# Values steps of two key tiles (three in the halves), and the group mean of the whole tails taken by VectorE

### Which function is being tuned?

```python
attn = jnp.einsum('bkhd,bnhd->bhkn', q, kmat) / DH
attn = jnp.where(full_mask[:, None, None, :], attn, -jnp.inf)
attn = jax.nn.softmax(attn.astype(jnp.float32), axis=-1).astype(q.dtype)
attn_out = jnp.einsum('bhkn,bnhd->bkhd', attn, v).reshape(b, k_len, H)
attn_out = attn_out @ out_w + out_b + residual
out = rmsnorm(attn_out, postnorm_w)
out = jax.nn.gelu(out @ mlp_w1 + mlp_b1) @ mlp_w2 + mlp_b2
...
_, out = jax.lax.scan(step, s0, rkvw)
out = jnp.moveaxis(out, 0, 1).reshape(b, l, e)
og = out.reshape(b, l, h, s_)
m = og.mean(-1, keepdims=True)
va = ((og - m) ** 2).mean(-1, keepdims=True)
og = ((og - m) / jnp.sqrt(va + 1e-05)).reshape(b, l, e) * gn_w + gn_b
x1 = x + og * g @ Wo.T
```

### Which lines change?

The `pv` step takes two key tiles in the whole sequences (four units of probabilities) and three in the halves, with the same six buffers; in the whole sequences the second `exp` step of a pair comes behind the `pv` step of the pair before. The waits are counted accordingly. In the whole tails `ojT` only transposes, multiplying by the identity; VectorE sums each group of 8 in PSUM and takes the mean away as it writes `SXr`, and ScalarE squares `SXr` (`gsq`) for the variance. The halves keep the matrices, under the name `ojc`. The merge table is a new one; of it the first and last lines are shown.

```diff
--- before.py
+++ after.py
@@ -41,7 +41,9 @@
 SET_BEFORE = (None, None, 0, 1, 1)
 REGION_BEFORE = (None, 0, 1, 2, 2)
 PE_V = (3, 4)
-WHOLE_PV = HALVED * QUADS * STAGES
+HALF_STAGES = STAGES // 2
+WHOLE_PV = HALVED * QUADS * HALF_STAGES
+WHOLE_UNITS = HALVED * QUADS * STAGES * 2
 WHOLE_OT = HALVED * QUADS
 ST_BANKS = 2
 UNIT_BANKS = 3
@@ -77,7 +79,7 @@
         ("add_k", "-"), ("add_r", "-"), ("td1", "A"), ("maag", "A"), ("k", "A"), ("td2", "A"), ("decay", "-"),
         ("mix_g", "D"), ("add_g", "-"), ("r", "A"), ("kv1", "-"), ("kv0", "-"), ("ruk", "-"), ("scan00", "-"),
         ("rs00", "-"), ("g", "D"), ("scan01", "-"), ("rs01", "-"), ("scan10", "-"), ("rs10", "-"), ("diag", "D"),
-        ("scan11", "-"), ("rs11", "-"), ("gate", "-"), ("wkv", "A"), ("ojT", "A"), ("gated", "-"), ("gvar", "-"), ("groot", "-"), ("gout", "-"),
+        ("scan11", "-"), ("rs11", "-"), ("gate", "-"), ("wkv", "A"), ("ojT", "D"), ("gsq", "-"), ("gated", "-"), ("gvar", "-"), ("groot", "-"), ("gout", "-"),
         ("ogT", "A"), ("wo", "D"), ("stat2", "-"), ("root2", "-"), ("z3", "-"), ("xcT", "A"), ("sx2", "-"),
         ("xk", "-"), ("kk", "A"), ("xr", "-"), ("rr", "A"), ("fv", "D"), ("out", "-"))
 HALF_SCAN = (("vk00", "D"), ("scan00", "-"), ("vk01", "D"), ("scan01", "-"), ("rs00", "-"), ("vk10", "D"), ("scan10", "-"),
@@ -85,6 +87,7 @@
 TAIL_V = tuple(e for e in TAIL if e[0] not in ("up2", "up3", "kv0", "kv1") and e[0][:4] != "scan" and e[0][:2] != "rs")
 _r = [n for n, _ in TAIL_V].index("r") + 1
 TAIL_V = TAIL_V[:_r] + HALF_SCAN + TAIL_V[_r:]
+TAIL_V = tuple(("ojc", "A") if e[0] == "ojT" else e for e in TAIL_V if e[0] != "gsq")
 _r = [n for n, _ in TAIL_V].index("diag") + 1
 TAIL_V = TAIL_V[:_r] + (("rs11", "-"),) + TAIL_V[_r:]
 TAIL_NAMES = {n for n, _ in TAIL + TAIL_V}
@@ -92,6 +95,7 @@
 VP = ("vp0", "vp1", "vp2")
 PLACED = tuple((f"st{h}{piece}", "AD"[piece]) for h in (0, 2, 1, 3) for piece in range(2))
 READS_LAST = {n: who for n, who in TAIL if who in "AD"}
+READS_LAST["ojc"] = "A"
 READS_LAST.update({n: "D" for n in KQ + ("oq", "vb", "mix_v", "mix_w", "mix_k", "mix_r") + tuple(n for n, _ in HALF_SCAN if n[0] == "v")}, **{n: "A" for n in VP + ("m",)}, **dict(PLACED))
 
 
@@ -100,14 +104,30 @@
 
 def ot_of(p):
 
-    return p // STAGES if p < WHOLE_PV else WHOLE_OT + (p - WHOLE_PV) // (STAGES // 2)
+    return p // HALF_STAGES if p < WHOLE_PV else WHOLE_OT + (p - WHOLE_PV) // 2
+
+
+def exps_of(p):
+
+    return 2 if p < WHOLE_PV else HALF_STAGES
 
 
 def exp_units(p, i):
 
     if p < WHOLE_PV:
-        return [(2 * p + u, p % STAGES, (2 * u, 2 * u + 1)) for u in range(2)]
-    return [(2 * p + i, 2 * ((p - WHOLE_PV) % (STAGES // 2)) + i, range(4))]
+        return [(4 * p + 2 * i + u, 2 * (p % HALF_STAGES) + i, (2 * u, 2 * u + 1)) for u in range(2)]
+    n = HALF_STAGES * (p - WHOLE_PV) + i
+    return [(WHOLE_UNITS + n, n % STAGES, range(4))]
+
+
+def units_through(p):
+
+    return 4 * (p + 1) if p < WHOLE_PV else WHOLE_UNITS + HALF_STAGES * (p - WHOLE_PV + 1)
+
+
+def pv_of(n):
+
+    return n // 4 if n < WHOLE_UNITS else WHOLE_PV + (n - WHOLE_UNITS) // HALF_STAGES
 
 
 def quad_of(o):
@@ -149,14 +169,16 @@
 
 def exp_stream():
     out = []
-    for p in range(WHOLE_PV + QT * QUADS * STAGES // 2):
-        steps = 1 if p < WHOLE_PV else 2
-        out += [("exp", p, i) for i in range(steps)]
+    for p in range(WHOLE_PV + QT * QUADS * 2):
+        late = p < WHOLE_PV
+        out += [("exp", p, i) for i in range(exps_of(p) - late)]
         if p:
             out.append(("pv", p - 1))
         o = ot_of(p)
         if p and o != ot_of(p - 1) and o % 2 == 0:
             out.append(("unit", "oq", o // 2 - 1))
+        if late:
+            out.append(("exp", p, 1))
     return out + [("pv", p), ("unit", "oq", o // 2)]
 
 
@@ -164,19 +186,18 @@
     return [({"-": "post", "2": "pair"}.get(who, "unit"), n, b) for n, who in (TAIL_V if b in PE_V else TAIL)]
 
 
-ORDER = ("k5 q s q k q2 v m q m q m2 s m3 q m q m4 v m8 s2 m3 x m2 v m v m x m k2 m v m x2 m2 x2 m x2 m x m2 x2 m k3 x "
...
-         "43")
+ORDER = ("s k5 q2 k q3 m q m2 v s m2 q m2 q m5 v m v m2 s x m6 k2 v m x m k2 x2 m2 k s x v x m3 x m k m x m2 0 m2 x m "
...
+         "4 3 2 3 43 2 4 3 43 2 45 32 2 4 3 4 2 32 22 42 33 4 3 4 3 43 32 2 4 32 4 3 43 2 4 32 42")
 
 
 def schedule():
@@ -323,6 +344,7 @@
                 self.mixed = {k: mixes[:, m] for m, k in enumerate("vkwr")}
                 self.mixed["g"] = self.Zf
                 self.stat, self.mv, self.ss, self.rstd = (k[i][:, a0:a1] for k in (stat_, mv_, ss_, rstd_))
+                self.gsum = gtmp_[i][:, a0 * H:a1 * H]
                 self.gvar, self.gtmp, self.grstd = (k[i][:, a0 * H:a1 * H] for k in (gvar_, gtmp_, grstd_))
 
             def state(self, c, lo, hi):
@@ -386,7 +408,7 @@
         v_out, v_in = sem("v_out"), [sem(f"v_in{c}") for c in range(C)]
         out_done = [sem(f"out_done{i}") for i in range(2)]
         names = ("xob xb sq rr1 rs1 z st1 mv1 rr2 rs2 z2 c0 sx xin mix_v mix_k mix_w mix_r mix_g "
-                 "wd ruk th wg bg kv0 kv1 sc00 sc01 sc10 sc11 p00 p01 p10 p11 gq gv ge gr gt gw gg "
+                 "wd ruk th wg bg kv0 kv1 sc00 sc01 sc10 sc11 p00 p01 p10 p11 gs gq gv ge gr gt gw gg "
                  "st2 mv2 rr3 rs3 z3 c1 sx2 xk xr kk fo kx0 kx1 ks0 ks1").split()
         did = {n: sem(f"did_{n}") for n in names}
 
@@ -594,8 +616,8 @@
                             pe.wait_ge(v_ones, 1)
                     if first and o:
                         pe.wait_ge(oT_taken, o)
-                    pe.wait_ge(exp_done, 2 * p + 2)
-                    units = [u for i in range(1 if n_q == TQ else 2) for u in exp_units(p, i)]
+                    pe.wait_ge(exp_done, units_through(p))
+                    units = [u for i in range(exps_of(p)) for u in exp_units(p, i)]
                     for n, nt, heads in units:
                         moving = probs[n % UNITS_P][:].rearrange("p a n -> p (a n)")
                         for k, j in enumerate(heads):
@@ -787,7 +809,20 @@
                                               X.PR[c][:, 4 * jj + j4, :], start=c == 0, stop=c == C - 1)
                         last.then_inc(unit_ready, 1)
                     elif name == "ojT":
-                        if b == 0:
+                        taken(pe, "diag", b)
+                        taken(pe, "wkv", b)
+                        bk = claim(name, b)
+                        for a in range(X.qt):
+                            for c in range(C):
+                                at = a * E + c * P
+                                mm(bk[:, at:at + P], X.VT[:, c, a * P:(a + 1) * P], ident[:], start=c == 0, stop=False)
+                            by_head = bk[:, a * E:(a + 1) * E].rearrange("p (h j) -> p j h", j=S)
+                            for jj in range(S // 4):
+                                last = mm(by_head[:, 4 * jj:4 * jj + 4, :], X.T[:, jj, a * P:(a + 1) * P],
+                                          ident[:].rearrange("p (j h) -> p j h", j=4), start=False, stop=jj == S // 4 - 1)
+                        last.then_inc(unit_ready, 1)
+                    elif name == "ojc":
+                        if X.t0 == 0:
                             pe.wait_ge(cen_ok, 3)
                         taken(pe, "diag", b)
                         taken(pe, "wkv", b)
@@ -832,7 +867,7 @@
                 if kind == "exp":
                     for n, _, _ in exp_units(*step[1:]):
                         if n >= UNITS_P:
-                            act.wait_ge(pv_done, (n - UNITS_P) // 2 + 1)
+                            act.wait_ge(pv_done, pv_of(n - UNITS_P) + 1)
                         act.wait_ge(st_ready, n + 1)
                         act_fn(probs[n % UNITS_P][:], pST[n % ST_BANKS][:], ACT.Exp, scale=1.0 / DH)\
                             .then_inc(exp_done, 1)
@@ -899,7 +934,10 @@
                         act_fn(hi[:, 512:NK], bk[:, 0:256], ACT.Identity, bias=col("k_b", c))
                         last = act_fn(hi[:, NK:NK + TQ], bk[:, 256:512], ACT.Identity, bias=col("q_b", c))
                     last.then_inc(kq_hi, 1)
-                elif name == "ojT":
+                elif name == "gsq":
+                    taken(act, "ojT", b)
+                    act_fn(X.Tr, X.SXr, ACT.Square).then_inc(did["gq"], 1)
+                elif name == "ojc":
                     bk = ready(act, name, b)
                     act_fn(X.Tr, tokens(X, bk), ACT.Square).then_inc(did["gq"], 1)
                     act_fn(X.SXr, tokens(X, bk), ACT.Copy).then_inc(taken_by["A"], 1)
@@ -911,7 +949,7 @@
                         if b == 0 and i == 0:
                             act.wait_ge(v_ones, 1)
                         if b >= 2 and i == 0:
-                            act.wait_ge(pv_done, STAGES * QUADS * (b - 1))
+                            act.wait_ge(pv_done, HALF_STAGES * QUADS * (b - 1))
                         at = 2 * i * NH * VW
```

(12 more changed lines are left out.)

### What does the profiler show before the change?

The page is one execution under the profiler, slowest core; times in us unless marked ns, Lnnn a source line. Parts: engine busy times, 40 slices in busy tenths (PEclk is TensorE's granted clock), DMA queues, the critical chain, the costliest instruction groups (busy, mean ns, idle before and its releaser), DMA issues. The chain is left out here.

```text
span 473.5 us, 8472 instructions
## 1 busy us (share of the span) xinstructions
PE 429.4 (91%) x3168; PEld 281.7 (59%) x3168; DVE 343.0 (72%) x707; ACT 228.8 (48%) x465; POOL 108.4 (23%) x123
## 2 busy tenths in 40 slices
PE   4868998999999999999999989899999998889585
PEld 2534544455557644668566545687676876867464
DVE  3776755637565488689899799766867785988884
ACT  2511575566575473364553645463347863513132
POOL 8000011211100021133311421600116252131420
PEclk9996999899999999999999989999999999999799
DMA  4689936165481070910204700300171000000001
GB/s 167 201 246 328 350 134 187 39 206 196 143 205 57 0 224 23 220 28 1 68 2 105 165 1 9 105 1 0 46 157 46 1 3 0 2 1 1 1 1 44
DMA packets 24074, 43.96 MB, mean 93 GB/s; under 512 B 2283, under 2 KB 18575, under 8 KB 22882
## 3 DMA queue, kind: packets, MB, share of 16 engines
q1 hardware_dynamic: 21922, 37.44, 28.0%
q10 hardware_dynamic: 2112, 6.00, 3.4%
HBM read 28.84 MB, written 14.52 MB: 92 GB/s over the span
## 5 line engine op out<-in xcount | busy, mean ns | idle before, releaser
L1154 DVE TENSOR_REDUCE mx<-pMX 128x1 f32<-128x512 f32 (+1 forms) x192 | 125.1, 685 | 44.8 <-PE pMX L566 44.0
L837 ACT ACTIVATE probs<-pST 128x512 f32<-128x512 f32 x192 | 104.9, 596 | 65.2 <-PE pST L581 63.5
L566 PE MATMUL pMX<-Kst,Qst 97*128 97x512 bf16 (+1 forms) x256 | 72.3, 343 | 11.6 <-DVE mx L1154 5.6
L581 PE MATMUL pST<-Qst,Kst 99*128 99x256 bf16 (+1 forms) x480 | 64.1, 255 | 2.6 <-ACT probs L837 0.8
L603 PE MATMUL pO<-probs,Vn 128*32 128x256 f32 (+1 forms) x960 | 62.2, 349 | 0.0
L581 PEld LDWEIGHTS pST<-Qst,Kst 99*128 99x128 bf16 x480 | 36.6, 98 | 33.9 <-ACT probs L837 15.9
L566 PEld LDWEIGHTS pMX<-Kst,Qst 97*128 97x128 bf16 x256 | 22.1, 99 | 46.3 <-DVE mx L1154 24.8
L1111 DVE TENSOR_TENSOR_SCAN A<-four,COL,A 128x256 f32<-128x256 f32 (+1 forms) x64 | 41.6, 710 | 0.2
L630 PE MATMUL pW<-hT,Wkq 128*128 128x256 f32 (+1 forms) x96 | 31.3, 471 | 6.1 <-DMA hT<-hT 6.1
L603 PEld LDWEIGHTS pO<-probs,Vn 128*32 128x32 f32 x960 | 20.6, 109 | 23.4 <-issue 18.1
L996 POOL TENSOR_TENSOR A<-A 128x1024 bf16<-128x1024 f32 x6 | 12.8, 2129 | 93.5 <-ACT A L866 93.5
(11 more groups left out here) (157 smaller groups left out, 664.2 us busy)
## 6 DMA issues: line engine op xcount, KB each, us to landing
Kst<-k_stack SPq DMA_DIRECT2D x15, 576.0 KB
A<-v_rows SPq DMA_DIRECT2D x6, 1024.0 KB, 9.4
k_stack<-A SPq DMA_DIRECT2D x8, 576.0 KB, 4.4
k_stack<-A SPq DMA_DIRECT2D x8, 384.0 KB, 2.7
Qst<-q_stack SPq DMA_DIRECT2D x15, 192.0 KB
hT<-hT SPq DMA_DIRECT2D x3, 768.0 KB, 7.1
Wsq<-w_sq ACTq DMA_DIRECT2D x1, 2048.0 KB, 18.1
q_stack<-A SPq DMA_DIRECT2D x8, 192.0 KB, 4.6
```

What stands on the lines that cost most here:

```text
L566: last = mm(pMX[n % 2][:, at:at + hi - lo], Qst[s][0:R_MASK + 1, h, qt * P:(qt + 1) * P], Kst[s][0:R_MASK + 1, h, lo:hi], start=True, stop ...
L581: last = mm(into[:, k * n_q:(k + 1) * n_q], Kst[s][0:R_LO + 1, h, nt * P:(nt + 1) * P], Qst[s][0:R_LO + 1, h, t0:t0 + n_q], start=True, st ...
L837: act_fn(probs[n % UNITS_P][:], pST[n % ST_BANKS][:], ACT.Exp, scale=1.0 / DH)\
L1154: v.tensor_reduce(dst, src, AX.X, ALU.max).then_inc(max_done, 1)
```

### How long did it take before?

| | |
|---|---|
| time, median of 3 (lowest to highest) | 476.56 us (475.46 to 476.63) |
| the profiled execution's own time | 475.29 us |
| its span | 473.5 us |
| PE (TensorE matmul) busy | 429.4 us, 91% |
| DVE (VectorE) busy | 343.0 us, 72% |
| ACT (ScalarE) busy | 228.8 us, 48% |
| POOL (GpSimd) busy | 108.4 us, 23% |
| mean granted TensorE clock | 0.975 |

### Did it help?

The changed kernel takes 461.05 us (median of 8 runs, 459.95 to 461.71); the kernel before took 475.73 us beside it (475.08 to 476.8).

The account below looks back on a forecast made before the run. The prediction took TensorE to bound the kernel where the change acts. Values steps (4.4 us) and group mean (2.9 us) save 7.3 us; less deductions of 1 and 1.5 us, that is 4.8 us less: 471.8 us, range 465 to 478.5.

Parts of the forecast that it names:

- What bounds the kernel: Middle stages: TensorE bounds, busy 56.1 and 58.0 of 60 us; only in the last 54 us do waits between engines set the pace.
- The price of a values step: On TensorE: filling and emptying the group costs 0.10 us a step; 44 steps fewer save 4.4 us.
- No new wait: Values steps: exponentials keep their distance of two units from the product that uses them, so no new wait was expected.
- The group mean: Whole tails: half as many columns take 2.9 us off TensorE; VectorE gets 5.7 us more.
- The deductions: Taken off TensorE's 7.3 us gain: 1 us for the last stage, 1.5 us for VectorE's new work holding up maxima.
- The merge table: Order of steps, new for every engine: no row prices it, so it is the larger part of the range.
- The other side: Table makes TensorE wait in middle stages or last halves' chain stand later: 10 us loss, 479 us; chance of slower 0.20.

### Why was the prediction right in direction and wrong in size?

**The outcome and its main cause.** The kernel became 14.7 us faster (461.05 from 475.73 us) because TensorE, which is busy for 91% of the span before and after, changes 43 times less (72 times instead of 115) from 128-wide matmuls to the 32-wide ones of the values steps, the products of the probabilities with the values, and back, in an order of steps that was laid out for that. With the new merge table alone the kernel took 0.9892 of the time before (0.9823 to 0.9962), some 5 us less. With the longer values steps added it took 0.9692 (0.9607 to 0.9778), another 9.5 us, and TensorE's busy time fell by 8.4 us, or by 11.2 us when its work in stretches at half clock (granted 0.5, 1.2 and not 2.4 GHz) is counted at the full clock, with no new waits (43.8 and 43.5 us without work). Putting the mean on VectorE as well moved it to 0.9686, which the runs can't tell from no change. With the old table the same longer steps made the kernel slower, 1.0082 of the time before: there too TensorE was busy for 6.7 us less, but its time without work rose from 44.1 to 55.5 us.

**What bounds the kernel: right.** TensorE was said to be the bound in all but the last stage. Its busy time fell by 13.0 us and the span by 13.5.

**The price of a values step: the step that failed.** The prediction took 0.10 us for filling and emptying a group of eight values matmuls, 4.4 us for 44 steps. It is 0.24 us: 0.10 on the way in, 0.14 on the way out, so 44 x 0.24 = 10.5 us. The prediction looked at the row of the values step alone (0.57 us against an estimate of 0.50), and its estimate of the pure work was too high as well. It set the hold of the values step, start to start, against a quarter of the record's length of eight full-width matmuls (1.99 us); their hold is 1.83 us there and 1.73 us in about half of such groups, a quarter of which is 0.46 or 0.43 us, and the second half of a long step takes 0.43 us. The 0.03 us that it rounded up from 0.07 to 0.10 was luck in the right direction. The price of going in stands in another row, that of the scores before it, which hold TensorE for 0.54 us in front of a values step and for 0.44 us in front of anything 128 wide. A small matmul of zeros in the middle of each of 36 long steps settles that it is the shape: 128 columns wide it made the step 1.26 us long and the kernel took 467.55 us (463.99 to 469.03); 32 columns wide, 1.02 us and 462.81 us (461.16 to 464.1). With 0.24 us in its place the prediction's sum gives 476.6 - 10.5 - 2.9 + 2.5 = 465.7 us, inside the range; for the 4.6 us that are left there are its deductions of 2.5 us and the merge table, which the sum put at nothing.

**"No new wait": right only with the new table.** The prediction expected none because two units of probabilities stay between an exponential and the product that uses it. That count was right, but it is not the only distance. Where two score steps stand close together with no values step between them, TensorE waits for ScalarE to empty one of two banks: with the longer steps in the old table 17 times, 8.4 us, against 0.8 us in the kernel before and 1.2 us in the changed one. Moving the second exponential step of each pair right behind the values step did not mend it but took 494.62 us, so this one wait is not the whole of the loss, and the rest of it is open.

**The group mean: about right for TensorE, of no weight.** The prediction took 2.9 us off TensorE and put 5.7 us on VectorE. The new reduction and subtraction take 4.2 us of VectorE; on TensorE the busy time fell by 1.8 us (418.2 to 416.4), by 2.1 us counted at the full clock and by 1.9 to 2.6 us in the other pairs of kernels that differ in the mean alone. In the time it can't be told from nothing. With the old table the same move made the kernel 0.7% slower (0.2% to 1.1%): TensorE did have 2.6 us less to do, but it stood without work for 4.0 us more and lost 4.1 us to a clock that was lower more often.

**The deductions: too cautious.** The prediction took off 1 us for the last stage and 1.5 us for VectorE, where the longer steps' gain came through whole under the new table (8.4 us busy, 8.7 us of span). For the last stage there was nothing to take off: the last values step of the kernel before starts 390 us into the run, ahead of the last stage (420 to 474 us), and the halves keep their matrices for the mean.

**The merge table: rightly called unpriced, but it is no mere spread.** It entered only as width of the range. It is worth about 1.1% by itself (0.4% to 1.8%) and decides the sign of the rest: with both other parts in place, 1.0174 under the old table and 0.9686 under the new. With it alone TensorE's busy time was 2.8 us less (426.6 against 429.4) and the span 3.1 us. Of the 2.8 us 1.2 are clock, since fewer busy stretches lay at half clock. The other 1.6 are work: five changes into the 32-wide shape fewer (110 against 115, as some values steps come to stand beside other narrow ones), 5 x 0.24 = 1.2 us, explain most of that. What else it moves is open.

**The other side.** The kernel was said to end slower if the new table made TensorE wait. It did not: 43.6 us without work against 44.1. Such waits came when the longer steps were put into the old table, 55.5 us.

### What carries over to other kernels?

To price a group of matmuls that fills only part of the array, read the hold of the group before it as well as its own, start to start and never by the length of the record, next to the same group in front of a full-width one; then count how many such changes of shape the kernel makes, and merge the groups where TensorE is the bound. When steps get longer in a kernel whose order of steps is fixed in a table, price the order together with the change: the same edit was worth 2% with an order laid out for it and cost 0.8% without. And compare busy time and idle time apart, since a change can do to the busy time all that it should and be lost in waits; ask of each busy time how much of it lay at half clock before two of them are compared.

### What did the runs show of the hardware?

- A change between 128-wide and 32-wide weights costs TensorE about 0.10 us going in and 0.14 us coming out, at full granted clock; the switch from bf16 to fp32 at equal width costs nothing that the timeline shows (0.44 us for four score matmuls either way).
- The transposes that write the maxima, with weights 8 columns wide ("128*8"), cost about as much against 128-wide neighbours: four score matmuls hold TensorE for 0.54 us in front of them and not 0.44, and two transposes of 128 columns hold it for 0.21 us, where two score matmuls of 128 columns take 0.11. From 32-wide to 8-wide weights the change costs hardly anything: eight values matmuls hold TensorE for 0.46 us in front of them, against 0.57 us in front of 128-wide ones.
- Of 8.6 us put in by the wide matmuls 4.7 us reached the median time of four executions. In the profiled ones TensorE's work at full clock rose by 7.9 us, while the time at half clock and the time without work both fell.
- Kernels that do nearly the same work differ in how long TensorE is busy at half clock (15.8 to 31.9 us of an execution in the traces here), which moves a busy time by up to 8 us with no change of work.
